# An attention and routed-FFN kernel on one core: the router's scores take a way through memory, and copies, casts, a table load and stand-in matmuls change places

## The chip, the cores and the metric

The kernel runs on one core of a Trainium2 chip. The metric is device time in microseconds (us). Before the change three runs took 387.61, 390.61 and 391.47 us, median 390.61. The engines are TensorE (PE; its weight loads are PEld), VectorE (DVE), ScalarE (ACT), GpSimd (POOL) and SyncE (SP), whose queue issues every DMA here.

## The reference

Eight sequences of 512 rows and 256 columns pass through one layer in float32:

```
x = x + attention(layernorm(x), Wq, Wk, Wv, Wo)
x = x + ffn(layernorm(x), w_router, w_block)

attention: 16 heads of 16 columns; w = sigmoid(q k^T / 4); w = w / (sum(w) + 1e-6); out = (w v) Wo^T
ffn:       scores = x . w_router            (one number per row)
           the 384 rows of 512 with the highest scores become gelu(row W_block); the others stay
```

So each row has to know how many rows of its own sequence have a higher score (ties go to the lower index).

## The kernel before, in words

**Batches and steps.** A batch is one sequence. Rows lie as 128 partitions by 4 chunks. The program is a row of steps b = -1 to 8 (steps 2 to 5 are a loop); each engine has its own `step(b, on)`, written out by hand, and engines meet at semaphores alone. In step b TensorE computes the attention of batch b; besides, batch b+1 is normalised, transposed, projected and stacked, and batch b-1 gets its output projection, second normalisation, router and FFN. Step 7 (`LAST`) works on halves of the queries, and step 8 is a `tail` that finishes batch 7.

**A step on TensorE.** It has 8 quads of 4 units. A unit is one pair of head groups by one chunk of keys: `scores` (L578) writes 128x1024 numbers of PSUM in two matmuls, and ScalarE's `sigmoid` (L807) turns them into `pr`. There are two such PSUM buffers, so the scores of unit n wait for the sigmoid of unit n-2. Quad r is: scores of two units, `weighted_sum` of quad r-1 (L601, into one PSUM bank, which VectorE's `normalise` must have emptied), scores of two more, and then the jobs of the quad from `QUAD_JOBS`: projections `qk` (L510), values `v`, output projection `y`, transposes `xt` (L495), the router's `sc` (L555), FFN product `h`. Jobs write one of three PSUM banks; `last_user` finds the job whose reader must have emptied the bank. All float32 products are three passes over operands that are split into a high and a low part: ScalarE makes the high one, VectorE or GpSimd the low one.

**The transposed input.** From batch 2 on `xn` isn't transposed by TensorE. SP writes it to memory (L405) and reads it back in blocks (`xn_b`, L413); VectorE turns the blocks (L992), ScalarE makes both high halves of `xn_t` (`hi_blocks`, L781) behind quad 2, and VectorE the low ones (`lo_blocks`, L998) after the second residual and its statistics (`stats_2(b - 1, 1)`). The job `qk` 0 of quad 3 waits for both.

**Queries and keys.** `split` holds their high and low parts. SP sends them to memory (`spill`, L365) and back as stacked rows (`stack`, L394), by head groups 0 to 3; the scores of group g wait for `stacked[g]`.

**The router.** VectorE computes `score` (L1020), 128 partitions by 4. In quad 4 TensorE transposes a broadcast of each column (L555) so that PSUM holds all 512 scores on every partition, ScalarE copies them to `s_row` (L786), and VectorE counts (`count_higher`, L1125 to L1129), compares the rank with 384 (`choose`), and goes on with `gelu_arg` (L1145), `normalise(b, 2)` and `gelu`. The gate of gelu is a sigmoid on ScalarE (L816), between the second and third sigmoid of quad 6. GpSimd makes the roots (L1456), the base and the output sum.

**SP's order in a middle step:** `xn` out, blocks in, spills 2 and 3, stack of groups 2 and 3, load of x for batch b+2 (L348), spills 0 and 1, stack of groups 0 and 1, reload of x for the residual, two outputs.

**Ends.** At the start ScalarE casts five weights ahead of everything, VectorE makes low parts of three, and TensorE runs stand-in matmuls (`warm_up`, L504) that compute nothing used. One call is two passes in the trace. In the tail there are stand-ins too (`WARM_NORM`), and batch 7's scores are still transposed by TensorE (`half_sc`) into `ps_s`. Gelu is there one function (L824), whose table ScalarE loads just ahead of it.

Of the kernel before, what the change touches and what calls it, by code (L numbers as in the profile page):

```python
# [19 lines left out]
F32 = mybir.dt.float32  # L20
# [77 lines left out]
def jobs_of(step):  # L98

    if not isinstance(step, int):  # L100
        return JOBS
# [41 lines left out]
def layer(nc, x, wq_t, wk_t, wv_t, wo_t, w_router, w_block, out):  # L143
    parts = nc.dram_tensor("qk_parts", (4 * PARTS + 2, P, S), F32, kind="Internal").ap()
    xn_d = nc.dram_tensor("xn_blocks", (P, TC, H), F32, kind="Internal").ap()
    x_d = x.rearrange("b (s p) h -> b p s h", p=P)
    out_d = out.rearrange("b (s p) h -> b p s h", p=P)

    with ExitStack() as ctx:
# [74 lines left out]
        blocks_in = sem("blocks_in")  # L224
        blocks_turned = sem("blocks_turned")
        spilled = [sem(f"spilled{i}") for i in range(2)]
        stacked = [sem(f"stacked{g}") for g in range(GROUPS)]
# [75 lines left out]

        WARM_START, WARM_FIRST = 16, 9
        WARM_TURN, WARM_NORM = 4, 6
        WARM_LAST = {0: (4, 1, ("qk", LAST, 3)), 3: (4, 1, ("qk", LAST, 3))}
# [11 lines left out]
        def last_user(step, n):  # L318

            jobs = jobs_of(step)  # L320
            for job in reversed(jobs[:n]):
                if job[3] == jobs[n][3]:
                    return job, 0

            before = JOBS if not isinstance(step, int) else [] if step == -1 else jobs_of(step - 1)
# [20 lines left out]
        def _(sp):  # L346
# [28 lines left out]
            def stack(value, half):  # L375

                sp.wait_ge(spilled[half], value["spilled", half])
                for g in (2 * half, 2 * half + 1):
# [5 lines left out]
                    pairs = slice(2 * g, 2 * g + 2)  # L384
                    for tile in range(2):

                        first_head = tile * HALF // 2 + 2 * (g % 2)
                        slot = 0
                        for run in RUNS:

                            first, apart = 2 * PARTS * half, 2 * PARTS - run
                            src = part_rows[first * D:(first + 2 * apart) * D].rearrange("(i r) h n -> r i h n", i=2)
# [5 lines left out]
                            slot += run  # L398

# [7 lines left out]
            def blocks_from_memory(value):  # L407
# [3 lines left out]
                for g in range(P // BLOCK):  # L411
                    width = HC * BLOCK
                    sp.dma_start(xn_b[g * BLOCK:(g + 1) * BLOCK, :, :].rearrange("j (t q) w -> j t q w", t=TC),  # L413
                                 by_row[:, :, :, g * width:(g + 1) * width]).then_inc(blocks_in, 16)

            def values(b, on):
# [23 lines left out]
                if on[-1]:  # L440
                    value["out", 0], value["out", 1] = nth(b - 1, 2, 0), nth(b - 1, 2, 1)
                if not isinstance(b, int):
                    value = {k: sp.to_reg(v) if v is not None else None for k, v in value.items()}
                return value

            def step(b, on):
# [10 lines left out]
                if on[2] and not first_batch:  # L457
                    sp.wait_ge(ln1_done, value["normed"])
                    load_x(b + 2)
                if on[1] and not first_batch:  # L460
                    spill(value, 0)
                    spill(value, 1)
                    stack(value, 0)
# [27 lines left out]
        def _(pe):  # L491
# [22 lines left out]
            def job(b, n):  # L514
# [33 lines left out]
                elif kind == "xt":  # L548
                    if i == 0:
                        pe.wait_ge(ln2_done, nth(m, 1))  # L550
                    mm = transposes(bank, xn2, i)
                elif kind == "sc":
                    pe.wait_ge(scored, nth(m, 1))
                    for t in range(TC):
                        mm = nc.tensor.transpose(ps[:, t * P:(t + 1) * P],  # L555
                                                 score[:, t:t + 1].broadcast_to([P, P]), ident[:, :])
                elif kind == "h":
# [211 lines left out]
        def _(act):  # L769
# [13 lines left out]

            def take_scores(b):
                act.wait_ge(ready["sc"], nth(b, 1))
                nc.scalar.copy(s_row[:, :], ps_m[BANK["sc", 0]][:, :]).then_inc(taken["sc"], 1)  # L786

            def first_part(b, i):
# [56 lines left out]

            def tail():
                half_hi_attention(3)
                half_hi(0)
                half_scores(0)
                half_hi(1)  # L850
                half_gelu_of(0)
                half_scores(1)
                half_gelu_of(1)

            def high_part(n):
# [4 lines left out]
            def behind(b, on, r):  # L860
# [11 lines left out]
                if r == 2 and on[1] and not (isinstance(b, int) and b + 1 < TURNED):  # L872
                    hi_blocks(b + 1, 0)
                    hi_blocks(b + 1, 1)
                for quad, kind, i, _, off in jobs_of(b):
# [6 lines left out]
                    elif kind == "nt":  # L882
                        hi_part(kind, b + off, i, xn_t)
                    elif kind == "xt":
                        hi_part(kind, b + off, i, xn2_t)
                    elif kind == "sc":
                        take_scores(b + off)
                    elif kind == "h":
                        square(b + off, i)

            def step(b, on):
# [3 lines left out]
                for r in range(QUADS):  # L895
                    if on[0]:
# [19 lines left out]
            nc.scalar.activation(unused[:, :], minus_half[:, :], ACT.Sigmoid)  # L916
            for i, (w, _) in enumerate(WEIGHTS):
                act.wait_ge(weight_in[i], 16)
                nc.scalar.copy(w[:, 0, :, :], raw[i]).then_inc(weight_hi, 1)
            run_steps(act, step)  # L920


        @block.vector
        def _(dve):
# [415 lines left out]
            def step(b, on):  # L1340
# [33 lines left out]
                if on[1]:  # L1374
                    split_rest(b + 1, 0)
                if first:
                    low_weights(3)
                if on[0]:
# [47 lines left out]
            nc.vector.tensor_tensor(of_slot[:, :], slots[:, :, 0], slots[:, :, 1], ALU.add).then_inc(slots_done, 1)  # L1426
            stats_1(0)
            low_weights(0)
            norm_1(0)
            low_weights(1)  # L1430
            low_weights(2)
            lo_part("nt", 0, 0, xn_t)
# [152 lines left out]
```

## Time and profile before

| what | value |
|---|---|
| three runs | 387.61, 390.61, 391.47 us |
| the profiled execution | 389.27 us, span 387.5 us |
| mean granted TensorE clock | 0.990 |
| busy: PE / DVE / ACT / POOL | 366.7 / 288.2 / 314.4 / 93.2 us |
| HBM traffic | 157 GB/s over the span |

The span runs from the first to the last instruction; the run's time has some work around it. Busy time overlaps between engines. The step from 153.00 to 196.15 us is one of the middle ones: in it PE was busy for 42.89 of 43.15 us, DVE for 34.78, ACT for 38.25 and POOL for 12.23.

### The profile page before, as it was taken

To read this page: it belongs to the slowest core of one execution; us is meant where nothing else is said; L and a number is where in the kernel's file an instruction comes from. 1 tells how busy PE (TensorE), PEld (TensorE's weight loads), DVE (VectorE), ACT (ScalarE), POOL (GpSimd) and SP (SyncE) were. 2 spreads that over 40 slices of the span, in tenths; PEclk is the share of its full clock that TensorE was granted. 3 is DMA by queue.
4 is the path that set the end of the run, shared out by engine and by line. 5 is a ranking of instruction groups with operands and counts; after the bars stand their busy time and mean duration, and the time that the engine had idled before them with its cause. 6 is when DMAs were issued, how large, how long until landed. Compare 5 with 4: busy or idle time off the path is not lost.

```text
span 387.5 us, 7994 instructions
## 1 busy us (share of the span) xinstructions
PE 366.7 (95%) x2718; PEld 210.7 (54%) x2718; DVE 288.2 (74%) x888; ACT 314.4 (81%) x389; POOL 93.2 (24%) x87
## 2 busy tenths in 40 slices
PE   6999999979999999999999999999999999998863
PEld 6864444526544565546554465545554456666563
DVE  5973436478967898588958898588958894587986
ACT  4477988878989898889989898889988896888822
POOL 4010011110821054111811063111811071110235
PEclk9999999999999999999999999999999999999996
DMA  6478478594968788697958787794958486910002
GB/s 203 161 193 158 115 159 169 167 182 167 180 186 204 169 176 203 187 149 195 195 190 184 170 160 193 211 215 121 210 192 164 136 161 220 148 18 3 2 27 81
DMA packets 44056, 61.27 MB, mean 158 GB/s; under 512 B 15936, under 2 KB 29120, under 8 KB 44032
## 3 DMA queue, kind: packets, MB, share of 16 engines
q1 hardware_dynamic: 44032, 60.96, 66.9%
q8 instruction: 14, 0.23, 0.3%
q14 instruction: 10, 0.08, 0.1%
HBM read 36.83 MB, written 24.12 MB: 157 GB/s over the span
## 4 chain that ended last, share of the span: by engine, by line
PE 79%; DVE 6%; DMA 4%; ACT 4%; issue 3%; POOL 1%; SPq 1%; DVEq 0%; POOLq 0%; ACTq 0%
PE ps_m L510 29%; PE ps_o L601 22%; PE ps_s L578 16%; ACT pr L807 3%; PE ps_o L650 3%; PE ps_s L628 2%; PE ps_o L504 2%; PE ps_m L495 2%; DMA qk_st<-qk_parts 2%; PE ps_s L510 1%; DMA qk_parts<-split 1%; DVE xn_t L998 1%; DMA xn_blocks<-xn 1%; DVE x L1115 1%; PE ps_m L555 1%
## 5 line engine op out<-in xcount | busy, mean ns | idle before, releaser
L807 ACT ACTIVATE pr<-ps_s 128x1024 f32<-128x1024 f32 x256 | 248.9, 1029 | 33.3 <-PE ps_s L578 28.4
L601 PE MATMUL ps_o<-pr,v_x 128*32 128x512 f32 x896 | 107.7, 598 | 0.3 <-DVE v_in L1101 0.2
L578 PE MATMUL ps_s<-qk_st 48*128 48x512 f32 x448 | 85.7, 452 | 2.4 <-DMA qk_st<-qk_parts 1.2
L578 PEld LDWEIGHTS ps_s<-qk_st 48*128 48x128 f32 x448 | 36.9, 184 | 66.2 <-ACT pr L807 52.4
L1461 POOL TENSOR_TENSOR att_t<-att,att_t 128x512 fp32r<-128x512 f32 x14 | 18.0, 1286 | 147.0 <-ACT att_t L800 147.0
L601 PEld LDWEIGHTS ps_o<-pr,v_x 128*32 128x32 f32 x896 | 23.4, 109 | 50.6 <-issue 49.5
L1456 POOL TENSOR_TENSOR rstd<-ve,minus_half 128x4 f32<-128x4 f32 x15 | 17.7, 1178 | 108.3 <-DVE ve L944 108.3
L1033 DVE TENSOR_TENSOR split<-ps_m,split 128x512 fp32r<-128x512 f32 x32 | 22.0, 689 | 17.9 <-ACT split L793 17.9
L1075 DVE STREAM_TRANSPOSE o_x<-ps_o 128x512 f32<-128x512 f32 x28 | 20.0, 716 | 15.0 <-PE ps_o L601 15.0
L793 ACT CAST split<-ps_m 128x512 fp32r<-128x512 f32 x32 | 19.1, 595 | 12.1 <-PE ps_m L510 12.1
L510 PE MATMUL ps_m<-xn_t,wq 128*128 128x512 f32 x96 | 26.4, 410 | 2.2 <-DVE xn_t L998 2.2
L510 PE MATMUL ps_m<-wv,xn_t 128*128 128x256 f32 x192 | 26.9, 289 | 0.0
L510 PE MATMUL ps_m<-wb,xn_t 128*128 128x256 f32 x192 | 26.7, 296 | 0.0
L510 PEld LDWEIGHTS ps_m<-wv,xn_t 128*128 128x128 f32 x192 | 23.6, 188 | 5.7 <-issue 5.7
L510 PEld LDWEIGHTS ps_m<-wb,xn_t 128*128 128x128 f32 x192 | 24.9, 199 | 1.7 <-issue 1.6
L510 PE MATMUL ps_m<-xn_t,wk 128*128 128x512 f32 x96 | 25.7, 402 | 0.0
L510 PE MATMUL ps_m<-wo,att_t 128*128 128x256 f32 x168 | 23.8, 290 | 0.0
L510 PEld LDWEIGHTS ps_m<-wo,att_t 128*128 128x128 f32 x168 | 20.8, 188 | 4.5 <-issue 4.3
L510 PEld LDWEIGHTS ps_m<-xn_t,wq 128*128 128x128 f32 x96 | 16.8, 188 | 9.5 <-issue 4.7
L992 DVE STREAM_TRANSPOSE xn_c<-xn_b 128x512 f32<-128x512 f32 x12 | 7.8, 690 | 18.2 <-DMA xn_b<-xn_blocks 18.2
L510 PEld LDWEIGHTS ps_m<-xn_t,wk 128*128 128x128 f32 x96 | 17.3, 188 | 4.5 <-issue 1.0
L1481 POOL TENSOR_TENSOR y_out<-base,h_out 128x512 f32<-128x512 f32 x14 | 18.0, 1284 | 5.6 <-PE ps_m L662 3.9
(127 smaller groups left out, 487.7 us busy)
## 6 DMA issues: line engine op xcount, KB each, us to landing
qk_st<-qk_parts SPq DMA_DIRECT2D x62, 256.0 KB, 5.7
qk_parts<-split SPq DMA_DIRECT2D x28, 512.0 KB, 3.8
qk_st<-qk_parts SPq DMA_DIRECT2D x62, 128.0 KB, 6.7
out<-y_out SPq DMA_DIRECT2D x16, 256.0 KB, 3.8
x_in<-in_L_attn_x SPq DMA_DIRECT2D x7, 512.0 KB, 9.2
x<-in_L_attn_x SPq DMA_DIRECT2D x7, 512.0 KB, 4.9
xn_blocks<-xn SPq DMA_DIRECT2D x6, 512.0 KB, 2.6
xn_b<-xn_blocks SPq DMA_DIRECT2D x24, 128.0 KB, 3.4
```

The source lines that it names most:

```text
L510: mm = nc.tensor.matmul(ps_out, left(l, c), right(r, c), start=c == 0 and n == 0, stop=c == HC - 1 and n == len(PASSES) - 1)
L578: mm = nc.tensor.matmul(ps_s[:, n % 2, tile * S:(tile + 1) * S], k_st[rows, pair, kc * P:(kc + 1) * P], q_st[rows, pair, :], start=True, s ...
L601: mm = nc.tensor.matmul(ps_o[j * VW:(j + 1) * VW, :], v_x[:, kc, GROUP * g + j, :], pr[:, p, kk, j, :], start=kc == 0, stop=kc == TC - 1)
L650: mm = nc.tensor.matmul(ps_o[j * VW:(j + 1) * VW, 0:Q], v_x[:, kc, GROUP * g + j, :], weights[:, j % 2, j // 2, :], start=kc == 0, stop=kc ...
L793: nc.scalar.copy(split_part(i, 0), ps_m[bank_of("qk", i, b)][:, :]).then_inc(part1, 1)
L807: nc.scalar.activation(pr[:, r % 2, kk, 2 * pair:2 * pair + 2, :].rearrange("p j q -> p (j q)"), ps_s[:, n % 2, :], ACT.Sigmoid, scale=SCA ...
L992: nc.vector.transpose(xn_c[:, own, :, :].rearrange("p s c j -> p (s c j)"), xn_b[:, own, :].rearrange("p s w -> p (s w)")).then_inc(blocks ...
L1033: nc.vector.tensor_tensor(split_part(i, 1), ps_m[bank_of("qk", i, b)][:, :], split_part(i, 0).bitcast(F32), ALU.subtract).then_inc(taken[" ...
L1075: nc.vector.transpose(o_x[:, :, :].rearrange("p c w -> p (c w)"), ps_o[:, :]).then_inc(o_turned, 1)
L1456: nc.gpsimd.tensor_tensor(rstd[:, :], ve[:, :], minus_half[:, :], ALU.pow).then_inc(rstd_done, 1)
L1461: nc.gpsimd.tensor_tensor(att_t[:, 1, i, :], att[:, i, :], att_t[:, 0, i, :].bitcast(F32), ALU.subtract).then_inc(att_lo, 1)
L1481: nc.gpsimd.tensor_tensor(y_out[:, chunks, :], base[:, chunks, :], h_out[:, chunks, :], ALU.add).then_inc(out_ready, 1)
```

## The change

1. **Scores.** The job `sc` is dropped from all steps' job lists (bank numbers stay). SP writes `score` as a row of 512 floats to memory, in row order, as soon as the router is done, and reads it back onto all partitions as `s_row`, between spills 0 and 1. `count_higher` waits for that read. The tail keeps its transposes.
2. **Blocks apart.** `hi_blocks(b + 1, 0)` stands between the second and third sigmoid of quad 2, `hi_blocks(b + 1, 1)` where both were. On VectorE `lo_blocks(b + 1, 0)` precedes `stats_2(b - 1, 1)`.
3. **Start.** ScalarE casts `wq` and `wk` first and the other weights after its second copy of the first `xn_t`; VectorE normalises before its first low part, and makes `wv`'s later. Stand-ins: 14 and 6 calls, before 16 and 9.
4. **Tail.** A gelu of 4 columns at its head has the table loaded; `half_scores(1)` precedes `half_gelu_of(0)`; 15 calls of stand-ins, before 6.
5. **Stacking** sends both tiles of one run before the next run.

```
-        WARM_START, WARM_FIRST = 16, 9
-        WARM_TURN, WARM_NORM = 4, 6
+        WARM_START, WARM_FIRST = 14, 6
+        WARM_TURN, WARM_NORM = 4, 15
...
+            def scores_to_memory(value):
+
+                sp.wait_ge(scored, value["routed"])
+                sp.dma_start(score_d.rearrange("(t p) -> p t", p=P), score[:, :], allow_slow_non_contiguous=True).then_inc(score_out, 16)
+
+            def scores_from_memory(value):
+
+                if value["ranked"] is not None:
+                    sp.wait_ge(rank_done, value["ranked"])
+                sp.wait_ge(score_out, value["score_out"])
+                sp.dma_start(s_row[:, :], score_d.rearrange("(a n) -> a n", a=1).broadcast_to([P, S])
+                             ).then_inc(row_in, 16)
...
                     load_x(b + 2)
+                if "routed" in value:
+                    scores_to_memory(value)
                 if on[1] and not first_batch:
                     spill(value, 0)
+                if "routed" in value:
+                    scores_from_memory(value)
+                if on[1] and not first_batch:
                     spill(value, 1)
...
-                elif kind == "sc":
-                    pe.wait_ge(scored, nth(m, 1))
-                    for t in range(TC):
-                        mm = nc.tensor.transpose(ps[:, t * P:(t + 1) * P],
-                                                 score[:, t:t + 1].broadcast_to([P, P]), ident[:, :])
...
             def tail():
+
+                nc.scalar.activation(unused[:, :], minus_half[:, :], ACT.Gelu_apprx_tanh)
                 half_hi_attention(3)
                 half_hi(0)
                 half_scores(0)
                 half_hi(1)
+                half_scores(1)
                 half_gelu_of(0)
-                half_scores(1)
                 half_gelu_of(1)
...
                 if r == 2 and on[1] and not (isinstance(b, int) and b + 1 < TURNED):
-                    hi_blocks(b + 1, 0)
                     hi_blocks(b + 1, 1)
...
                             gate(b - 1, 0)
+                        if r == 2 and on[1] and not (isinstance(b, int) and b + 1 < TURNED):
+                            hi_blocks(b + 1, 0)
                         sigmoid(b, 4 * r + 2)
...
-                dve.wait_ge(taken["sc"], nth(b, 1))
+                dve.wait_ge(row_in, nth(b, 16, 15))
...
+                if turning:
+                    lo_blocks(b + 1, 0)
                 if on[-1]:
                     stats_2(b - 1, 1)
                 if turning:
-                    lo_blocks(b + 1, 0)
                     lo_blocks(b + 1, 1)
```

## Rows read from the trace of the kernel before

**Rows 1.** The page's chain of waits: shares of the span by engine.
```profile
PE 79%; DVE 6%; DMA 4%; ACT 4%; issue 3%; POOL 1%; SPq 1%; DVEq 0%; POOLq 0%; ACTq 0%
```

**Rows 2.** List of waits, whole span: us in total, times, longest us.
```profile
PE ps_m L510 <- DVE xn_t L998: 2.2, 6, 1.2
```

**Rows 3.** Timeline of PE, quads 3 and 4: start, duration, engine, line, operation, [idle before].
```profile
167.93 1.08 PE L578 MATMUL ps_s<-qk_st 48*128 48x512 f32 x4
169.18 1.67 PE L510 MATMUL ps_m<-xn_t,wq 128*128 128x512 f32 x6 [0.18 <-DVE xn_t L998]
...
173.97 0.65 PE L555 MATMUL ps_m<-ident,score 128*128 128x128 f32 x4
174.46 0.60 PE L495 MATMUL ps_m<-ident,xn 128*128 128x128 f32 x4
```

**Rows 4.** Timeline of ACT in the same step.
```profile
163.65 1.94 ACT L807 ACTIVATE pr<-ps_s 128x1024 f32<-128x1024 f32 x2 [0.52 <-PE ps_s L578]
165.48 1.14 ACT L781 CAST xn_t<-xn_c 128x512 fp32r<-128x512 f32 x2
...
185.60 0.64 ACT L816 ACTIVATE h_sig<-gate_in 128x512 f32<-128x512 f32 x1
```

**Rows 5.** Timeline of DVE in the same step.
```profile
165.50 0.69 DVE L1115 TENSOR_TENSOR x<-ps_m,x 128x512 f32<-128x512 f32 x1 [0.58 <-PE ps_m L510]
...
167.84 1.29 DVE L998 TENSOR_TENSOR xn_t<-xn_c,xn_t 128x512 fp32r<-128x512 f32 x2
...
171.89 0.42 DVE L1020 CUSTOM_DVE_ANT_0 product<-xn,wr 128x256 bf16<-128x256 f32 x1
...
178.59 0.74 DVE L1127 TENSOR_SCALAR_CACHE_REDUCE higher<-s_row,score 128x512 bf16<-128x512 f32 x1
...
184.31 1.28 DVE L1145 SCALAR_TENSOR_TENSOR gate_in<-gate_in,ps_m 128x512 f32<-128x512 f32 x2
```

**Rows 6.** Timeline of PE in step 1.
```profile
84.45 0.73 PE L578 MATMUL ps_s<-qk_st 48*128 48x512 f32 x4 [1.19 <-DMA qk_st<-qk_parts]
```

**Rows 7.** Timeline of PE in the last step.
```profile
349.95 0.65 PE L495 MATMUL ps_m<-ident,xn 128*128 128x128 f32 x4 [1.26 <-ACT s_row L786]
```

**Rows 8.** DMA: load issued on SP; landings of x_in, xn_b; queue; one spill.
```profile
166.59 0.40 SPq L348 DMA_DIRECT2D x_in<-in_L_attn_x  x1
...
DMA to landing us min/median/max: 2.8/9.0/10.3
...
L413 SPq DMA_DIRECT2D xn_b<-xn_blocks x24: 597/636/698, 68.2 to 286.2; - x24
...
DMA to landing us min/median/max: 2.7/3.4/3.8
...
q1 hardware_dynamic: 44032, 60.96, 66.9%
...
qk_parts<-split SPq DMA_DIRECT2D x1, 512.0 KB, 2.8
```

**Rows 9.** Timeline of the start.
```profile
7.32 0.69 DVE L1040 TENSOR_TENSOR wq<-pr,wq 128x512 fp32r<-128x512 f32 x1 [0.88 <-ACT wq L919]
...
10.15 1.06 ACT L774 CAST xn_t<-ps_m 128x512 fp32r<-128x512 f32 x2
```

**Rows 10.** Timeline of the tail; last, windows (PE, PEld, DVE, ACT, POOL busy; PEclk; DMA).
```profile
369.89 0.41 ACT L832 CAST att_t<-att 128x256 fp32r<-128x256 f32 x1 [2.49 <-DVE att L1197]
...
371.96 1.50 PE L504 MATMUL ps_o<-ident 128*128 128x128 f32 x12
...
376.38 2.90 PE L510 MATMUL ps_m<-wb,xn_t 128*128 128x256 f32 x12
...
377.36 1.28 ACT L824 ACT_TABLE_LOAD   x1
...
380.22 0.48 DVE L1256 TENSOR_SCALAR_CACHE_REDUCE higher<-s_row,score 128x256 bf16<-128x256 f32 x1 [0.56 <-ACT s_row L843]
...
376.00:378.00 2.00, 2.00 (x11) 2.00 (x12) 1.96 (x10) 1.23 (x2) 1.25 (x2) 0.60 0.00 0
```

More of the change, by code:

```diff
@@ L98, in jobs_of, with all_jobs @@
 def jobs_of(step):
+    return [job for job in all_jobs(step) if job[1] != "sc"]
+def all_jobs(step):
     if not isinstance(step, int):
@@ L145, in layer @@
     xn_d = nc.dram_tensor("xn_blocks", (P, TC, H), F32, kind="Internal").ap()
+    score_d = nc.dram_tensor("score_rows", (S,), F32, kind="Internal").ap()
     x_d = x.rearrange("b (s p) h -> b p s h", p=P)
@@ L225, in layer @@
         blocks_turned = sem("blocks_turned")
+        score_out = sem("score_out")
+        row_in = sem("row_in")
         spilled = [sem(f"spilled{i}") for i in range(2)]
@@ L323, in last_user @@
                     return job, 0
-            before = JOBS if not isinstance(step, int) else [] if step == -1 else jobs_of(step - 1)
+            before = jobs_of(step) if not isinstance(step, int) else [] if step == -1 else jobs_of(step - 1)
             for job in reversed(before):
@@ L384, in stack @@
                     pairs = slice(2 * g, 2 * g + 2)
[L385 to L392, printed above, removed]
+                    for run, slot in ((RUNS[0], 0), (RUNS[1], RUNS[0])):
+                        first, apart = 2 * PARTS * half, 2 * PARTS - run
+                        src = part_rows[first * D:(first + 2 * apart) * D].rearrange("(i r) h n -> r i h n", i=2)
+                        for tile in range(2):
+                            first_head = tile * HALF // 2 + 2 * (g % 2)
                             row = tile * TILE + slot * D
@@ L397, in stack @@
                                          .rearrange("r i h n -> r i (h n)")).then_inc(stacked[g], 16)
-                            slot += run
             def blocks_to_memory(value):
@@ L441, in values @@
                     value["out", 0], value["out", 1] = nth(b - 1, 2, 0), nth(b - 1, 2, 1)
+                if on[-1] and on[0]:
+                    value["routed"] = nth(b - 1, 1)
+                    value["score_out"] = nth(b - 1, 16, 15)
+                    value["ranked"] = None if isinstance(b, int) and b == 1 else nth(b - 2, 4, 0)
                 if not isinstance(b, int):
@@ L782, in hi_blocks @@
                                ).then_inc(hi["nt"], 1)
-            def take_scores(b):
-                act.wait_ge(ready["sc"], nth(b, 1))
-                nc.scalar.copy(s_row[:, :], ps_m[BANK["sc", 0]][:, :]).then_inc(taken["sc"], 1)
             def first_part(b, i):
@@ L850, in tail, with high_weights @@
                 half_hi(1)
+                half_scores(1)
                 half_gelu_of(0)
-                half_scores(1)
                 half_gelu_of(1)
+            def high_weights(i):
+                act.wait_ge(weight_in[i], 16)
+                nc.scalar.copy(WEIGHTS[i][0][:, 0, :, :], raw[i]).then_inc(weight_hi, 1)
             def high_part(n):
@@ L883, in behind @@
                         hi_part(kind, b + off, i, xn_t)
+                        if isinstance(b, int) and b == -1 and i == 1:
+                            for n in range(2, len(WEIGHTS)):
+                                high_weights(n)
                     elif kind == "xt":
                         hi_part(kind, b + off, i, xn2_t)
-                    elif kind == "sc":
-                        take_scores(b + off)
                     elif kind == "h":
@@ L916, in _ @@
             nc.scalar.activation(unused[:, :], minus_half[:, :], ACT.Sigmoid)
-            for i, (w, _) in enumerate(WEIGHTS):
-                act.wait_ge(weight_in[i], 16)
-                nc.scalar.copy(w[:, 0, :, :], raw[i]).then_inc(weight_hi, 1)
+            high_weights(0)
+            high_weights(1)
             run_steps(act, step)
@@ L1376, in step @@
                 if first:
+                    low_weights(2)
                     low_weights(3)
@@ L1427, in _ @@
             stats_1(0)
+            norm_1(0)
             low_weights(0)
-            norm_1(0)
             low_weights(1)
-            low_weights(2)
             lo_part("nt", 0, 0, xn_t)
```

## The prediction

> **What bounds the kernel now.** I read the chain of waits first: TensorE holds 79% of it, VectorE, DMA and ScalarE 4 to 6% each [rows 1]. A gain has to shorten TensorE's sequence or a wait inside it; a new wait of another engine costs only when it reaches TensorE. The list of waits then shows one that returns in all six batches whose transposed input goes through memory: TensorE's query projection waits for `xn_t`, 2.2 us in total, at worst 1.2 [rows 2]. The timelines show the rest. In quad 3 of a middle step the four score matmuls take 1.08 us, where other sets take 0.73, because the sigmoid they overwrite is late; then come 0.18 us of wait, and the projection starts at 169.18 [rows 3]. ScalarE had been idle for 0.52 us before 163.65 and then put both block copies, 1.14 us, ahead of the next quad's sigmoids [rows 4]. VectorE was idle for 0.58 us before 165.50 and worked off the second residual and its statistics before either low half at 167.84 [rows 5]. All times below that are not said to be of another step are in this one.
>
> **Block copies and low halves apart (steps 1 to 6).** Nothing is added. The copy of half 0 moves behind the second sigmoid of quad 2, into the 0.52 us in which ScalarE waited for TensorE [rows 4]; VectorE turns the blocks before its first residual, so in this step they are there. One copy, some 0.5 us at its cadence, remains ahead of quad 3's sigmoids, so these start 0.5 us sooner and the stretched set shrinks from 1.08 to about 0.73. Low half 0 fills VectorE's 0.58 us; half 1 then ends at about 168.65 and not 169.13. The matmuls end at 168.6, so the projection starts at 168.65: 0.53 us won a step. Router and normalisation behind it don't move, as they wait for GpSimd's root of the same variance. If ScalarE's gap is gone in a step, the copy delays two sigmoids by 0.5 us instead. That happens in step 1, whose turned blocks come late; but there TensorE waits 1.19 us for stacked heads before 84.45 [rows 6], a wait which absorbs the loss and would absorb the gain. Five steps: -2.6 us.
>
> **Scores through memory (seven batches).** Removed from TensorE: four transposes of a broadcast column, 0.65 us long, but the next group starts 0.49 us after them [rows 3]: 7 x 0.49 = -3.4 us. ScalarE loses a copy of 0.5 us beside them, which it needs, since quad 4 gives it four copies. In the last step TensorE waited another 1.26 us before 349.95 for that copy to free the bank [rows 7]; ScalarE's later sigmoids bind next there, so I take 0.3 of it.
>
> Added: two DMAs on SP's queue, and a wait of VectorE. The write is 512 pieces of 4 bytes, the read 128 rows of 2 KB. On SP each costs 0.4 to 0.7 us: the blocks' reads, also 512 pieces each, take 0.64 [rows 8]. SP waits for the router before it sends the first spill, but the router (ends 172.3, from the row at 171.89 [rows 5]) precedes the low half which that spill waits for, so the spill goes out 0.1 us late. Behind the second new wait stand the read and spill 1; spill 1 was not sent before 178 and the heads stacked from it are wanted in the next step, over 5 us after they land. These cost nothing.
>
> The data's path is what matters. The write is queued behind the load of the next input, sent at 166.59 and landed 10.3 us later, at 176.9; that is the longest of its kind, and with the median of 9.0 it is 175.6 [rows 8]. The pieces themselves: of four reads of 512 pieces sent 0.64 apart the first lands after 2.7 us and the fourth after 3.8 [rows 8], so each occupies (3 x 0.64 + 1.1) / 3 = 1.0 us: 0.3 to 1 us more; I take 0.3, since a 4-byte piece carries a sixty-fourth of their bytes. The read has no row; a spill of 512 KB in 2 KB pieces landed in 2.8 us with the queue empty, and the fastest input load, 256 KB, also in 2.8 [rows 8]. Half a spill's pieces should take 2.1 to 2.8, I take 2.4. So the row lands at 175.6 + 0.3 + 2.4 = 178.3 in a middle step, at 179.6 in this one.
>
> When is it wanted? VectorE, which doesn't wait for the row today, began counting at 178.59 [rows 5]; with the step 1.02 us shorter it arrives at 177.57. Behind the count stand the rank, the gelu argument and `normalise(b, 2)`. First to suffer is ScalarE: its gate started at 185.60 [rows 4], the first half of the argument ended at 184.95 (184.31 plus half of 1.28 [rows 5]). So the count may slip 0.65 us, to 178.2 or 178.3, before ScalarE stalls, and its next sigmoids have 0.1 us before TensorE stalls too. The middle steps are just at this edge, this one 1.3 us over it; the sixth has no input load ahead. I put 2.0 us on all seven: +2.0. Without any lateness it would be 0; the other end is in the rivals.
>
> The Trainium skill (DMA: Bandwidth & Descriptors, specifications) says that transfers under 512 B fall off line rate because the DMA engine reads, modifies and writes. The profile has no small writes to memory, only small reads, so nothing here confirms it; it speaks against this edit.
>
> **Start.** Low half of `wq` (0.69 us, cadence 0.6) leaves VectorE's path to the first normalisation [rows 9]; that then waits for GpSimd's root and starts 0.35 us earlier. The four stand-in passes taken off ahead of the transposes (0.12 us each, as in [rows 10]) make room for TensorE to follow. ScalarE's three later weight casts leave the path of the first `xn_t` copies, which came at 10.15 right behind them [rows 9]; the copy starts at about 9.6, and VectorE's low halves and the first projections 0.6 earlier. The moved casts fall into ScalarE's wait for those projections; `wv`'s low half costs VectorE 0.6 us behind them, which is what it had won. -0.65 us.
>
> **Tail.** Between stand-ins and the second transposes TensorE was idle, and the wb product ran with a granted clock that averages 0.60 over 376 to 378, part of it at the lower of the two levels (1.2 GHz, not 2.4): 12 passes took 2.90 us, and about 1.6 at full clock [rows 10] (six passes of twice the columns took 1.67 [rows 3]). The 12 stand-ins took 1.50 us from 371.96; 30 take 3.75 and end at 375.7, just ahead of the second transposes, which stand before the product. So the product ends 1.3 us sooner, the score transposes behind it too, and their copy now precedes gelu. VectorE's wait for it, 0.56 us before 380.22 [rows 10], goes; then VectorE's own counting binds: -0.56 us. Gelu 0 slips behind that copy, but GpSimd, which takes it up, is at its base sums until later. The table load (1.28 us) moves from 377.36 to after the last sigmoid, at 367.4, where ScalarE idles 2.49 us before 369.89 [rows 10]; with its 0.2 us activation it ends at 368.9, 1.0 ahead. The Trainium skill (ScalarE: Activation LUTs, What ACT_TABLE_LOAD costs) puts a drain of 1.38 us on each load; by that the cast at 369.89 would start 0.2 late and the tail win 0.4.
>
> The order of the stacking DMAs moves no byte out of its group's semaphore: 0.
>
> **Sum.** -2.6 - 3.4 - 0.3 + 2.0 - 0.65 - 0.56 = -5.5 us. The profiled execution took 389.27, span 387.5 and 1.8 around it: 383.8. The median of the three runs is 1.3 higher and would give 385.1. I predict 384.3.
>
> **Rivals.** (a) *The row is late in every step: slower.* If each 4-byte piece takes the mean packet's time, 66.9% x 16 x 387.5 / 44032 = 94 ns [rows 8], 32 pieces an engine take 3.0 us and not 0.3. Lateness then is 2.7 us more: 2.7 in a middle step, 4.0 in this one, 1 to 2 in the two whose load lands early or is missing and in the last, about 17 in all for my 2.0, so -7.5 becomes +9.4: 399. It decides at 1.1 us of further delay, where the stalls eat the 7.5. For it: the edge is already reached. Against: 512 pieces of 256 bytes pass in about a microsecond. The page's read-modify-write is this rival's mechanism by another name. (b) *DMA binds next: no difference.* Step 1 already waits for stacked heads [rows 6]; if the others do once TensorE reaches quad 4 half a microsecond sooner, -2.6 is lost and 387 remains. Against it: no other step shows that wait, though the trace tells no margin in a row. (c) *The stand-ins are too long.* At half clock 30 passes end at 379.5 and hold back the second transposes for 3 us: 387. Against: the 12 passes of today, at 0.125 us each, are at the full clock.
>
> Chances: forecast 0.55, (b) 0.20, (a) 0.18, (c) 0.07. About 1% (3.9 us) is what a measurement here can tell: faster 0.57, within 1% 0.25, slower 0.18. The forecast's own range is 381 to 387 (row on time in all steps: -7.5; late by half a microsecond more in each: about -2.7). For 8 in 10 it is 380.5 to 394, which takes in (b), (c) and the milder half of (a).
>
> **What would show it.** Right: no transposes of `score`; VectorE waits for the row by 0 to 2 us before counting; ScalarE's gate waits for its argument only in some steps; the quad-3 set at 0.73 us and no wait for `xn_t`; granted clock at 1.00 through the tail. Wrong: waits for the row over 2 us in most steps, a landing of the write over 1 us behind the load ahead, or TensorE waiting for stacked heads beyond step 1.

## The result, and the profile after

The changed kernel takes **444.43 us** (median of four runs, 443.67 to 445.26), the kernel before in the same comparison 389.44 us: a ratio of 1.141, 95% interval 1.134 to 1.148. I had forecast 384.3 us and a range up to 394.0. The profiled execution took 444.18, its span 442.4.

The page of the changed kernel: busy time by engine, the clock granted in 40 slices, the chain of waits (shares of the span, by engine and by line), and the data's two DMAs (KB each, us to landing; none is given for the write).

```profile
PE 379.8 (86%) x2698; PEld 211.5 (48%) x2698; DVE 283.4 (64%) x888; ACT 310.9 (70%) x383; POOL 92.5 (21%) x87
...
PEclk9999999996999979997999969998799979998697
...
PE 39%; DMA 17%; issue 16%; DVE 16%; POOL 7%; ACT 4%; SPq 0%; DVEq 0%; POOLq 0%; ACTq 0%
PE ps_o L624 12%; PE ps_m L538 12%; DMA score_rows<-score 11%; PE ps_s L601 8%; DMA s_row<-score_rows 5%; ACT pr L826 3%; PE ps_o L673 3%; DVE higher L1153 2%; DVE xn L976 2%; POOL rstd L1483 2%; PE ps_s L651 1%; POOL y_out L1508 1%; DVE higher L1151 1%; DVE product L1046 1%; PE ps_s L538 1%
...
s_row<-score_rows SPq DMA_DIRECT2D x7, 256.0 KB, 4.2
...
score_rows<-score SPq DMA_DIRECT2D x7, 2.0 KB
```

TensorE's share of the chain falls from 79% [rows 1] to 39%. DMA holds 17% of it, nearly all of that in the two new DMAs. TensorE has 20 instructions fewer than before, yet is busy longer. The list of waits (us in total, times, longest) shows the new chain link by link:

```profile
DVE higher L1153 <- DMA s_row<-score_rows: 60.8, 7, 10.1
...
ACT h_sig L835 <- DVE gate_in L1171: 41.5, 6, 8.4
...
PE ps_s L601 <- ACT pr L826: 38.1, 8, 7.7
...
SPq L431 <- DMA score_rows<-score: 51.5, 6, 9.3
...
SPq L432 <- DMA score_rows<-score: 9.9, 1, 9.9
```

VectorE waits for the row in each of the seven batches, ScalarE's gate waits for VectorE, TensorE waits for a score bank that ScalarE, in order behind that gate, has not read. In the last step TensorE waits instead, 9.1 us, for a bank that VectorE is late to empty. SP shows where the time is: 51.5 + 9.9 us of waiting for the *write* to complete. One middle step on SP, VectorE, ScalarE and TensorE (start, duration, [idle before]):

```profile
179.51 0.40 SPq L356 DMA_DIRECT2D x_in<-in_L_attn_x  x1
185.92 0.37 SPq L425 DMA_DIRECT2D score_rows<-score  x1
...
195.17 0.34 SPq L432 DMA_DIRECT2D s_row<-score_rows  x1
...
199.62 0.75 DVE L1153 TENSOR_SCALAR_CACHE_REDUCE higher<-s_row,score 128x512 bf16<-128x512 f32 x1 [8.41 <-DMA s_row<-score_rows]
...
204.96 0.63 ACT L835 ACTIVATE h_sig<-gate_in 128x512 f32<-128x512 f32 x1 [6.65 <-DVE gate_in L1171]
...
206.56 1.71 PE L601 MATMUL ps_s<-qk_st 48*128 48x512 f32 x4 [6.02 <-ACT pr L826]
208.20 3.64 PE L624 MATMUL ps_o<-pr,v_x 128*32 128x512 f32 x16
```

The load sent at 179.51 is 6.4 us old when the write goes out; the write is complete at most 9.25 us later, when SP sends the read, and the row lands at 199.6. TensorE's stall is 6.02 us, and then its work is slow as well. The windows around it (length, PE busy, and so on; PEclk is the granted clock, third number from the end):

```profile
199.00:206.00 7.00, 1.53 (x12) 1.33 (x12) 6.31 (x28) 1.04 (x2) 1.50 (x2) 0.92 0.73 174
206.00:214.00 8.00, 7.32 (x36) 2.95 (x36) 6.32 (x21) 5.46 (x7) 6.67 (x6) 0.64 1.00 213
214.00:238.00 24.00, 24.00 (x164) 11.72 (x164) 17.80 (x49) 20.90 (x26) 2.70 (x2) 1.00 0.72 177
```

After the idle stretch the granted clock averages 0.64 over 206 to 214, so it was for a good part at the lower of the two levels (1.2 GHz, not 2.4): four score matmuls take 1.71 us and sixteen of the next kind 3.64, where the same shapes take 0.73 and 1.92 at full clock. From 214 it is 1.00 again.

### The profile page after: what moved, and what is told of

It reads as the page before. It is cut to its first block, busy times and chain, and to the rows that moved or that the text cites. A ratio compares the mean times of both kernels' runs of the same rounds, so it can differ in the third digit from the quotient of the medians.

```text
span 442.4 us, 7961 instructions
## 1 busy us (share of the span) xinstructions
PE 379.8 (86%) x2698; PEld 211.5 (48%) x2698; DVE 283.4 (64%) x888; ACT 310.9 (70%) x383; POOL 92.5 (21%) x87
## 4 chain that ended last, share of the span: by engine, by line
PE 39%; DMA 17%; issue 16%; DVE 16%; POOL 7%; ACT 4%; SPq 0%; DVEq 0%; POOLq 0%; ACTq 0%
PE ps_o L624 12%; PE ps_m L538 12%; DMA score_rows<-score 11%; PE ps_s L601 8%; DMA s_row<-score_rows 5%; ACT pr L826 3%; PE ps_o L673 3%; DVE higher L1153 2%; DVE xn L976 2%; POOL rstd L1483 2%; PE ps_s L651 1%; POOL y_out L1508 1%; DVE higher L1151 1%; DVE product L1046 1%; PE ps_s L538 1%
## 5 line engine op out<-in xcount | busy, mean ns | idle before, releaser
L601 PE MATMUL ps_s<-qk_st 48*128 48x512 f32 x448 | 90.4, 474 | 38.9 <-ACT pr L826 38.1
L624 PE MATMUL ps_o<-pr,v_x 128*32 128x512 f32 x896 | 117.0, 643 | 0.3 <-DVE v_in L1127 0.2
L601 PEld LDWEIGHTS ps_s<-qk_st 48*128 48x128 f32 x448 | 38.6, 192 | 108.2 <-ACT pr L826 86.0
L1153 DVE TENSOR_SCALAR_CACHE_REDUCE higher<-s_row,score 128x512 bf16<-128x512 f32 (+3 forms) x28 | 15.2, 542 | 60.8 <-DMA s_row<-score_rows 60.8
L624 PEld LDWEIGHTS ps_o<-pr,v_x 128*32 128x32 f32 x896 | 24.4, 114 | 55.5 <-issue 54.5
L835 ACT ACTIVATE h_sig<-gate_in 128x512 f32<-128x512 f32 x14 | 8.7, 630 | 41.5 <-DVE gate_in L1171 41.5
L673 PE MATMUL ps_o<-pr,v_x 128*32 128x256 f32 x256 | 17.5, 414 | 9.4 <-DVE o_x L1208 9.1
L538 PE MATMUL ps_m<-wb,xn_t 128*128 128x256 f32 x192 | 25.3, 286 | 0.0
L538 PEld LDWEIGHTS ps_m<-wb,xn_t 128*128 128x128 f32 x192 | 23.5, 188 | 1.7 <-issue 1.5
L1495 POOL TENSOR_TENSOR base<-xn,passed 128x512 f32<-128x512 f32 x12 | 12.5, 1039 | 49.4 <-DVE passed L1167 49.4
```

The costliest lines, as they stand in the source:

```text
L538: mm = nc.tensor.matmul(ps_out, left(l, c), right(r, c), start=c == 0 and n == 0, stop=c == HC - 1 and n == len(PASSES) - 1)
L601: mm = nc.tensor.matmul(ps_s[:, n % 2, tile * S:(tile + 1) * S], k_st[rows, pair, kc * P:(kc + 1) * P], q_st[rows, pair, :], start=True, s ...
L624: mm = nc.tensor.matmul(ps_o[j * VW:(j + 1) * VW, :], v_x[:, kc, GROUP * g + j, :], pr[:, p, kk, j, :], start=kc == 0, stop=kc == TC - 1)
L673: mm = nc.tensor.matmul(ps_o[j * VW:(j + 1) * VW, 0:Q], v_x[:, kc, GROUP * g + j, :], weights[:, j % 2, j // 2, :], start=kc == 0, stop=kc ...
L1153: nc.vector.tensor_scalar(higher[:, t, t * P:S], s_row[:, t * P:S], own, None, ALU.is_gt, ALU.add, accum_out=count[:, t, 1:2])
L1495: nc.gpsimd.tensor_tensor(base[:, chunks, :], xn2[:, chunks, :], passed[:, chunks].unsqueeze(2).broadcast_to([P, 2, H]), ALU.mult).then_in ...
```

## Experiments

"Before" stands for the kernel before, run on the same chip in the same session.

### 1 and 2: the scores back on TensorE, then also the blocks together again

```
 # 1: the changed kernel, with
+                elif kind == "sc":          # four transposes, as before
+                    pe.wait_ge(scored, nth(m, 1))
 ...
-                dve.wait_ge(row_in, nth(b, 16, 15))
+                dve.wait_ge(taken["sc"], nth(b, 1))   # and no DMA of scores
 # 2: 1, with the block copies and low halves together as before
```

Expected of 1: 

> The kernel after with the router's scores transposed by TensorE again and copied by ScalarE; all other edits stay. Theory (the way through memory carries the whole loss, about 58 us): 383.5 to 387 us, a ratio of 0.985 to 0.994 to the kernel before, no wait of VectorE for a row, granted clock 0.99. Rival (another edit loses too, for instance the copies of blocks apart): over 391 us.

Expected of 2: 

> The first kernel of this call with the two block copies and low halves together again, as before the change; start and tail stay changed. If the block copies apart win 0.53 us in five steps, this one is 2.6 us slower than the first kernel of the call; if the copies cost, it is faster. Start and tail alone should leave it 0.7 to 1.2 us under the kernel before (388.2 to 388.8).

Measured: kernel 1 takes **383.18 us** (383.0 to 383.83, six runs; before 387.91), ratio 0.9874 [0.9852, 0.9896]. Kernel 2 takes 386.49, ratio 0.9958 [0.9940, 0.9975]. Kernel 1's timeline of TensorE at quad 3, and its window from this projection to the same one of the next step:

```profile
164.26 0.73 PE L606 MATMUL ps_s<-qk_st 48*128 48x512 f32 x4
164.92 1.66 PE L538 MATMUL ps_m<-xn_t,wq 128*128 128x512 f32 x6
```

```profile
164.92:207.54 42.62, 42.62 (x302) 22.91 (x300) 34.77 (x104) 38.22 (x48) 12.23 (x11) 1.00 0.75 185
```

So everything in the change except the way of the scores gains 4.7 us, and from kernel 1 to the changed kernel, which differ in that way alone, it is 61 us. The quad-3 set takes 0.73 us and the projection follows it at its cadence, as forecast. The step from one such projection to the next is 42.62 us here; the window of the changed kernel over the same two projections reads:

```profile
182.17:233.03 50.86, 44.71 (x298) 23.03 (x296) 33.93 (x104) 37.85 (x47) 12.15 (x11) 0.93 0.77 160
```

That is 8.24 us more a step: TensorE is idle for 50.86 - 44.71 = 6.15 and busy for 2.09 more, although it has four transposes fewer. Over the whole span the same split is 62.6 against 16.5 us of idle time (+46) and 379.8 against 364.8 of busy time (+15).

### 3: the scores through memory alone

```
 # the kernel before, with only the write, the read, the wait of VectorE,
 # and no "sc" job; blocks, start, tail and stacking as before
```

Expected: 

> The kernel before with the scores through memory as its only edit. Theory: the loss is all here: 444 to 450 us, SP waits 8 to 10 us for the write of the scores in each of seven steps, granted clock 0.93 to 0.95. Rival (the loss needs the interplay with the moved copies): under 420 us.

Measured: 445.11 us, ratio 1.146 [1.142, 1.150]; the chain is there without any other edit. Alone the way through memory costs 57.2 us (445.11 against 387.91). The changed kernel, which has the other edits too, is at 1.141, within the intervals the same: with the row late, the 4.7 us that the other edits gain in kernel 1 don't show. From the list of waits of 3:

```profile
DVE higher L1146 <- DMA s_row<-score_rows: 57.2, 7, 8.9
...
SPq L433 <- DMA score_rows<-score: 51.9, 6, 10.3
```

### 4: a row that doesn't wait for the write

```
-                sp.wait_ge(score_out, value["score_out"])
-    ... score_d.rearrange("(a n) -> a n", a=1).broadcast_to([P, S])
+    ... w_block[0:2], as many bytes, in the same pattern   # the write is still sent
```

The row holds weights here, so the ranks aren't those of the scores; the work after it is of the same size.

Expected: 

> The kernel after, but the row that VectorE waits for is read from a weight matrix in memory and not behind the write; the write of the scores is still sent and only waited for at the very end. The ranks are not the scores' then. Theory (the write's latency, not its load on the queue, is the price): the row lands some 4 us after the router; VectorE waits 0 to 1 us; 380 to 386 us. Rival A (the small pieces clog the queue for everybody): over 400 us. Rival B (the read of one row by 128 partitions is the slow leg): over 395 us, with waits of several us for the row.

Measured: 422.9 us, ratio 1.090 [1.087, 1.093]. I had believed that only the latency of two chained DMAs counts, and that this kernel would be fast. It is not. In the middle steps the read now goes out 1.0 us after the write and **lands 10.0 us later** (median; first fence below, of the query on the row's tile; then the list of waits, and SP in one step), where it took 4.2 when sent after the write had completed.

```profile
DMA to landing us min/median/max: 7.7/10.0/10.4
```

```profile
DVE higher L1153 <- DMA s_row<-in_L_ffn_w_block: 38.5, 7, 6.5
```

```profile
179.00 0.37 SPq L425 DMA_DIRECT2D score_rows<-score  x1
179.60 0.36 SPq L373 DMA_DIRECT2D qk_parts<-split  x1
180.00 0.47 SPq L431 DMA_DIRECT2D s_row<-in_L_ffn_w_block  x1
```

In those steps the input load and spill 0 are ahead of the read too. The last step has neither, and there the read is sent 0.42 us after the write and still takes 7.7 us (SP, then VectorE):

```profile
374.75 0.38 SPq L425 DMA_DIRECT2D score_rows<-score  x1
375.17 0.50 SPq L431 DMA_DIRECT2D s_row<-in_L_ffn_w_block  x1
...
382.90 0.74 DVE L1153 TENSOR_SCALAR_CACHE_REDUCE higher<-s_row,score 128x512 bf16<-128x512 f32 x1 [3.75 <-DMA s_row<-in_L_ffn_w_block]
```

It lands 8.15 us after the write was sent, and the changed kernel's write takes 8.40 in that step: the read isn't reported done until the write is nearly so. Landing is here the moment at which the waiting engine is released. Whether the read's data were held up, or only its report of completion, the trace doesn't tell. What about the write is slow: the number of pieces, their size, their target, or their place?

### 5 to 11: seven forms of the write

All are the changed kernel with another write; the read goes out after it is complete. In 5 the row holds the scores in another order, which the rule for ties doesn't follow. In 6 to 11 the read takes weights in place of the scores, in the same pattern, so that the form of the write is free. So none of the seven computes the exact ranks; they price the path and are no replacement for it.

```
 5  score_d.rearrange("(p t) -> p t"), score[:, :]                128 pieces of 16 B, adjacent
 6  score_d[512, 128], xn2[:, :, 0:128]                           512 pieces of 512 B
 7  score_d[512, 128][:, 0], score[:, :]                          512 of 4 B, 512 B apart
 8  score_d[0:128], score[:, 0:1]                                 128 of 4 B, adjacent
 9  an SBUF tile, score[:, :]                                     512 of 4 B, not to memory
 10 score_d[512, 16][:, 0], score[:, :]                           512 of 4 B, 64 B apart
 11 score_d.rearrange("(p t) -> p t"), a tile two floats apart    512 of 4 B, adjacent,
                                                                  neighbours from one partition
```

Expected of 5: 

> The kernel after, but the scores are written in the order (partition, chunk): 128 pieces of 16 bytes and not 512 of 4. The row then holds the scores in another order, so ranks are not exact at ties and own blocks. If the price goes by the number of pieces, the write takes a quarter of its 8.4 us in the quiet last step, some 2 to 3 us, and the kernel lands at 390 to 405 us. If it goes by bytes below a line or by the fact that the write is small at all, it stays at 440 or more.

Expected of 6: 

> The kernel after, but the write that SP waits for sends 512 pieces of 512 bytes (columns of xn2, each piece to its own 512 bytes), and the row is read from a weight matrix behind that wait. Theory (partial writes are slow, many pieces are not): the write lands in 2.5 to 3.5 us in the last step and the kernel takes 385 to 400 us. Rival (512 pieces to memory are slow of any size): 8 us and over 430.

Expected of 7: 

> The kernel after, but the 512 pieces of 4 bytes go each to its own 512 bytes of memory; the row is read from a weight matrix behind the wait. Theory C (pieces from different DMA engines collide in the same memory line): the write lands in about 3 us in the last step, 385 to 400 us in all. Theory S (each small write costs by itself, wherever it goes): 8 us again and 435 to 450.

Expected of 8: 

> The kernel after, but only the first chunk's scores are written: 128 adjacent pieces of 4 bytes; the row is read from a weight matrix behind the wait. If the price goes by the number of pieces that share lines, the write takes about 1.9 + 6.5 / 4 = 3.5 us in the last step and the kernel 390 to 398 us. If it goes by the longest run of pieces on one line (16 either way), it stays at 8 us.

Expected of 9: 

> The kernel after, but the 512 pieces of 4 bytes are written into another tile of on-chip memory, two floats apart; the row is read from a weight matrix behind the wait. If the price belongs to writes to memory, this lands in about 2 us and the kernel takes 383 to 395. If it belongs to 4-byte pieces as such, it stays over 430.

Expected of 10: 

> The kernel after, but the 512 pieces of 4 bytes lie 64 bytes apart in memory (eight to 512 bytes); the row is read from a weight matrix behind the wait. In the quiet last step the write took 8.4 us when the pieces were adjacent and 1.9 when each had its own 512 bytes. If pieces collide within 64 bytes or less, it takes about 2 us here and the kernel 386; if within 512 bytes, it lies between, 4 to 6 us, and the kernel takes over 400.

Expected of 11: 

> The kernel after, but the write sends 512 adjacent pieces of 4 bytes in the order (partition, chunk), from a tile of zeros two floats apart, so that 64 bytes of memory hold 16 pieces of four neighbouring partitions; in the change they hold pieces of 16 partitions. The row is read from a weight matrix behind the wait. If only pieces of different DMA engines hold each other up, this lands in 2 to 3 us and the kernel takes about 388; if any 16 small writes to the same 64 bytes do, it is 8 us again and over 435.

The last step has no input load ahead of the write, so the time from sending the write to sending the read is taken as the write's own ("write, last step" in the table). Each is one reading from one trace. SP's rows of that step, of the changed kernel, of 7 and of 8:

```profile
391.84 0.38 SPq L425 DMA_DIRECT2D score_rows<-score  x1
400.24 0.34 SPq L432 DMA_DIRECT2D s_row<-score_rows  x1
```

```profile
344.76 0.38 SPq L425 DMA_DIRECT2D score_rows<-score  x1
346.66 0.36 SPq L432 DMA_DIRECT2D s_row<-in_L_ffn_w_block  x1
```

```profile
379.09 0.34 SPq L425 DMA_DIRECT2D score_rows<-score  x1
386.01 0.36 SPq L432 DMA_DIRECT2D s_row<-in_L_ffn_w_block  x1
```

| write | pieces in 64 B of memory | write, last step, us | VectorE's wait for the row, us in 7 | run, us | ratio |
|---|---|---|---|---|---|
| changed kernel: 512 x 4 B adjacent | 16 | 8.40 | 60.8 | 444.43 | 1.141 |
| 11: 512 x 4 B adjacent, by partition | 16 | 6.62 | 50.9 | 435.82 | one run |
| 8: 128 x 4 B adjacent | 16 | 6.92 | 47.7 | 428.78 | one run |
| 5: 128 x 16 B adjacent | 4 | 2.32 | 16.6 | 389.87 | 1.0058 [1.0023, 1.0092] |
| 6: 512 x 512 B | under 1 | 2.35 | 12.9 | 387.99 | 1.0024 [0.9989, 1.0059] |
| 10: 512 x 4 B, 64 B apart | 1 | 1.93 | 12.8 | 386.31 | one run |
| 7: 512 x 4 B, 512 B apart | 1 | 1.90 | 11.7 | 386.31 | 0.9968 [0.9946, 0.9991] |
| 9: 512 x 4 B into SBUF | - | 2.10 | 10.7 | 385.78 | 0.9943 [0.9908, 0.9979] |

Neither the size nor the number of pieces sets the price: 512 pieces of 4 bytes pass in 1.9 us (7, 10), while a quarter as many take 6.9 (8), and 512 pieces of 512 bytes, 128 times the data of the changed kernel's write, take 2.35. Nor does it take sixteen partitions: in 11 the pieces in 64 bytes come from four, and it is still 6.6. What the three slow forms share, and the fast ones lack, is sixteen separate writes into the same 64 bytes of memory. The distance of 64 bytes is enough to be rid of it (10), so the stretch in which pieces hold each other up is 64 bytes or less. Its size isn't settled: no run has 4-byte pieces between 4 and 64 bytes apart, and if it were 16 bytes, each piece of 5 would have one of its own. With a quarter of the 64-byte stretches, 8 still takes 82% of the time of the whole write, which fits stretches that go side by side, at the price of one of them; that is one trace against one. What happens inside such a stretch, no run shows.

With the fast forms the row lands 3.4 us after it is sent in 7 and 3.5 in 9. But they don't reach kernel 1. The wait for the row, 11 to 17 us in seven batches, is still there:

```profile
DVE higher L1153 <- DMA s_row<-in_L_ffn_w_block: 11.7, 7, 2.8
...
ACT h_sig L835 <- DVE gate_in L1171: 6.3, 5, 1.5
...
PE ps_s L601 <- ACT pr L826: 5.5, 11, 0.8
```

```profile
170.74 0.37 SPq L425 DMA_DIRECT2D score_rows<-score  x1
...
174.00 0.36 SPq L432 DMA_DIRECT2D s_row<-in_L_ffn_w_block  x1
```

Both are of 7. In this step the write takes 3.3 us behind the load, the read lands 3.3 later at 177.3, and VectorE was there 1.4 us before. So a write of this form makes this idea a loss of 3.1 us against kernel 1 (386.31 to 383.18, each against nearly the same time of before), not one of 61.

### 12: the order of the stacking DMAs alone

```
 # the kernel before, with
-                    for tile in range(2):
-                        for run in RUNS:
+                    for run, slot in ((RUNS[0], 0), (RUNS[1], RUNS[0])):
+                        for tile in range(2):
```

Expected: 

> The kernel before with one edit: each group's stacking DMAs go out run by run, both tiles of one run before the next. It asks where 2.2 us went that the second experiment's trace saves in step 1 beyond what its edits explain: in the profiled execution of before the blocks' read was sent 4.2 us after the blocks' write (63.98 to 68.17), TensorE then waited 1.23 us before 81.63 and 1.19 us for stacked heads before 84.45; in the second experiment the same pair is 63.69 to 66.33 and neither wait is there. Theory A, as predicted: the order is worth nothing (ratio 1.000, within 0.2%), and both waits belonged to one slow transfer in that one execution; then the read here goes out about 2.6 us after the write and the wait for stacked heads is missing, though the time is that of before. Theory B: the order brings the first heads sooner and saves the 1.2 us: ratio 0.997. Theory C: the waits belong to the kernel before and neither the order nor chance removes them: they stand in this trace too, ratio 1.000, and the start's edits are what removed them.

Measured: 387.11 us (386.33 to 387.91, twelve runs; before 387.77), ratio 0.9971 [0.9950, 0.9993], and a trace without the wait of [rows 6]:

```profile
64.69 0.34 SPq L403 DMA_DIRECT2D xn_blocks<-xn  x1
67.33 2.73 SPq L411 DMA_DIRECT2D xn_b<-xn_blocks  x4
...
81.33 1.64 PE L508 MATMUL ps_m<-xn_t,wq 128*128 128x512 f32 x6 [0.23 <-DVE xn_t L996]
...
12.94 1.65 PE L508 MATMUL ps_m<-xn_t,wq 128*128 128x512 f32 x6
```

Theory C falls. Two things speak for theory A, one slow transfer in the one profiled execution of before: the blocks' write completed within 2.64 us here, against 4.2, and the two traces lie apart by no more than the waits can explain. The projection of quad 3 in step 2, in before and then in 12:

```profile
126.01 1.67 PE L510 MATMUL ps_m<-xn_t,wq 128*128 128x512 f32 x6 [0.18 <-DVE xn_t L998]
```

```profile
124.47 1.66 PE L508 MATMUL ps_m<-xn_t,wq 128*128 128x512 f32 x6 [0.19 <-DVE xn_t L996]
```

Before is 1.54 us behind there, and 1.6 at the end (387.5 against 385.9). Its profiled execution took 389.27 us, where the median of its runs here is 387.77, so most of its executions can hardly hold these waits. Theory B is left with the ratio, 0.3% below 1, whose interval just excludes 1; whether the order wins that much stays open.

## Why the prediction was wrong, step by step

**The scores' path through memory: the step that failed.** The chain that it sets off is rival (a)'s: the row late in every step, VectorE, ScalarE's gate, then TensorE. What makes the row late isn't: rival (a) priced each piece by itself. In the sum, the term for lateness was +2.0 us for seven batches, and the measured loss is 61 against kernel 1. Two terms behind it were mis-sized.

- *The write.* I took 0.3 us of pieces behind the load ahead, and for the rival 3.0. It took 8.4 us with no load ahead. In the middle step shown it took 9.25, sent 6.4 us after the load, so it was complete 15.7 us after the load was sent and not 9.3. The price came from reads of 256-byte pieces [rows 8]; a write of 4-byte pieces has no row there, and I scaled by bytes. The bound of 3.0, from the mean packet, looked like the worst case, yet was no bound at all. It priced pieces as independent, and experiments 7, 8, 10 and 11 show that the price hangs on how near they lie. With the pieces apart the term is right in the middle steps: in 7 the read goes out 8.8 to 9.4 us after the load was sent in steps 2 to 5, where I had 9.0 + 0.3.
- *The read.* I took 2.4 us; its median is 4.2 in the changed kernel and 3.4 to 3.8 with the fast writes. The spill's 2.8 had been measured with an empty queue [rows 8]; the row is read right ahead of spill 1 and behind spill 0.

I weighed the Trainium skill's line (DMA: Bandwidth & Descriptors, Specifications) that transfers under 512 B lose line rate to read-modify-write, and called it the rival's mechanism by another name. It points the right way: pieces that share a stretch of memory are what such a cycle could make wait for each other, though no run shows the cycle. But the runs don't follow the size: pieces of 4 bytes take 1.9 us when 64 B apart, 512-byte pieces 2.35. The same page (Anatomy of one DMA, which describes DMAs issued from GpSimd) says of the wait for a write's completion: "This can cause a surprisingly long delay especially when the write target is HBM." With the pieces 64 bytes apart memory took 1.9 us, and SBUF 2.1 with pieces two floats apart, so here memory is not the slower target.

**What stands behind the write.** I wrote that the read and spill 1 stand behind SP's new wait and that this costs nothing. For spill 1 that holds: in the changed kernel no matmul waits for stacked heads, and one weight load waits 0.4 us. But experiment 4 shows that the row comes late without any wait of SP: a read sent 1.0 us after the write lands after 10.0. This wasn't in the sum or in a rival.

**Stalls turn into a lower clock.** I priced a stall at its length. Each step's stall of 6 us was followed by TensorE work at the lower level, 2.6 us more a step (2.09, and 0.49 for the transposes that are gone). Seven of them are some 18 us; less the 3.4 us of transposes that is the 15 us by which TensorE is busy longer than in kernel 1.

**The transposes that went.** -3.4 us was right as a size (the step of kernel 1 holds them at the same 0.49 cadence), and was given back: even with the best write to memory, 7 stands 3.1 us behind kernel 1. If the transposes are worth 3.4, the path costs about 6.5 us at its best, where I had put 2.0. The -0.3 for the last step no run measures alone.

**Blocks apart.** Forecast 0.53 us a step and -2.6. Kernel 2 against 1: 386.49 - 383.18 = 3.3 us. The mechanism holds row by row. The size was short by step 1, where I had the stacked heads' wait [rows 6] absorb the gain; neither trace has that wait, and the projection of quad 3 in step 1 starts at 79.79 in kernel 1 and at 80.35 in kernel 2. Rival (b), DMA binding next, is out: TensorE waits for stacked heads in neither.

**Start.** Forecast -0.65. Normalisation and the first copy move as forecast (7.92 to 7.57, and 10.15 [rows 9] to 9.70, against a forecast of 9.6), and the first projection starts at 11.75, where experiment 12, whose start is that of before, has it at 12.94:

```profile
11.75 1.64 PE L538 MATMUL ps_m<-xn_t,wq 128*128 128x512 f32 x6 [0.31 <-DVE xn_t L1053]
```

The profiled execution of before has it at 12.21, between these two, so one trace of each can't give the size better than 0.5 to 1.2 us.

**Tail.** Right in mechanism, half in size. The stand-ins end just ahead of the second transposes, the product takes 1.68 us in place of 2.90 [rows 10], the granted clock is 1.00 there, and rival (c) is out (timeline, then a window):

```profile
422.58 1.28 ACT L867 ACT_TABLE_LOAD   x1
423.88 0.20 ACT L867 ACTIVATE unused<-minus_half 128x4 f32<-128x4 f32 x1
425.06 0.41 ACT L851 CAST att_t<-att 128x256 fp32r<-128x256 f32 x1 [0.98 <-DVE att L1223]
...
427.13 3.51 PE L532 MATMUL ps_o<-ident 128*128 128x128 f32 x30
431.17 0.63 PE L696 MATMUL ps_m<-ident,xn 128*128 128x128 f32 x4 [0.53 <-DVE xn L1263]
431.55 1.68 PE L538 MATMUL ps_m<-wb,xn_t 128*128 128x256 f32 x12
```

```profile
431.00:433.00 2.00, 1.83 (x16) 1.86 (x17) 1.97 (x10) 0.59 (x1) 1.08 (x1) 1.00 0.00 0
```

The cast has 0.98 us to spare, so the moved table load costs nothing. From the first transposes of the tail to the end, kernel 1 is some 0.3 us shorter than before, not 0.56; why the rest is missing I didn't isolate. Start, tail and stacking together are kernel 2's 0.4% against before (by the interval 1.0 to 2.3 us; forecast 1.2).

The Trainium skill (ScalarE: Activation LUTs, What ACT_TABLE_LOAD costs) adds a drain of 1.38 us to each load, by which the cast would have been late (by 0.4 us; my 0.2 had left out the small activation). The trace disagrees for this place: from the start of the load to the next activation it is 1.30 us (422.58 to 423.88).

**The sum with measured terms.** Without the scores' path -4.7 us (kernel 1, against the 387.91 of its comparison), where my terms other than the scores' gave -2.6 - 0.65 - 0.56 = -3.8. With the -3.4 for the transposes that is -8.1 for a row in time, near the -7.5 that I had before lateness; no run had the row in time, so this stays an estimate. The forecast turned on one price, for which no row of the profile was near, and the chance I gave to its failing, 0.18, was too small for that. The upper end of my own range has a slip too: half a microsecond more in seven steps is 3.5, which makes -2.0 of -5.5 and not -2.7.

## What to carry to other kernels

Scaling by bytes failed for a DMA form that the trace didn't show: when a change hangs on such a form, measure that DMA first, alone, and until then give its failure an even chance. Scattering a tile's columns into one contiguous row of memory in 4-byte pieces is the form to avoid; with each piece in 64 bytes of its own, or with 16 bytes a partition, it was fast. And a path over memory that starts and ends within one step needs the latency of two chained completions, here 1.9 + 3.4 us at best, so here it could replace half a microsecond of TensorE only with more than 5 us of slack between producer and consumer.

## What the runs showed of the hardware

- Adjacent 4-byte writes, sixteen in each 64 bytes of memory: 8.4 us to complete for 512 of them, 6.6 in another order, 6.9 for 128. 128 adjacent writes of 16 bytes: 2.3. 512 of 4 bytes, one per 64 bytes: 1.9.
- A 256 KB read sent 0.42 us after the slow write, with nothing else ahead, was reported landed after 7.7 us (10.0 in the median of seven, 1.0 behind it in the middle steps); sent after a fast write had completed, 3.4.
- After an idle stretch of 6.02 us TensorE ran at a granted clock averaging 0.64 over the window that begins about where the stall ends (206 to 214), and matmuls that take 0.73 and 1.92 us took 1.71 and 3.64.
